# Score maxima from groups of four 32-row matmuls in a cross-attention and feed-forward kernel

### Which function is being tuned?

```python
qh = (q @ Wq.T).reshape(N, S_, HEADS, HEAD_DIM).transpose(0, 2, 1, 3)
kh = (k @ Wk.T).reshape(N, S_, GROUPS, HEAD_DIM).transpose(0, 2, 1, 3)
vh = (v @ Wv.T).reshape(N, S_, GROUPS, HEAD_DIM).transpose(0, 2, 1, 3)
...
score = jnp.einsum('bhqd,bhkd->bhqk', qh, kh) / math.sqrt(HEAD_DIM)
attn = jax.nn.softmax(score, axis=-1)
out = jnp.einsum('bhqk,bhkd->bhqd', attn, vh)
...
x = x + _L0_xattn_ref(_layernorm(x, axis=-1), ctx_2048, ctx_2048, ...)
x = x + _L0_ffn_ref(_layernorm(x, axis=-1), ...)   # (gelu(x @ w0) * (x @ w1)) @ w2, in fp8
```

### What does the change do?

The score matmul of 128 rows by 512 columns becomes two matmuls of 32 rows by 256 columns, which read the keys themselves (khl) and need no masked copy. Four of them form a group. A group fills both banks of a pair, with the two sides (two sets of 32 rows) in different banks, and one maximum reads both banks (1,024 elements in a row). A pair of batches now has eight groups; the first goes to banks T0 and T1 and all others to A0 and A1. Two groups are issued in slots 17 and 18, then one in each of the first six feed-forward units, ahead of the unit's second run of matmuls. The masked copy, its DMA, its first filling on ScalarE and its zeroing on GpSimd go.

```diff
--- before.py
+++ after.py
...
-SBANKS = 2 * HPG
+SGROUPS = HPG
+NSG = NB * SGROUPS
...
-S_EARLY = {True: {16: 1, 17: 1, 18: 2}, False: {15: 1, 16: 1, 17: 1, 18: 2}}
-M_EARLY = {True: {17: 1, 18: 1}, False: {16: 1, 17: 1, 18: 1}}
-EARLY_BANK = {True: ("T0", "T1"), False: ("G1", "T0", "T1")}
+S_EARLY = {17: 1, 18: 1}
+M_EARLY = {18: 1}
+S_UNITS = {4: (2, 2, 1, 1), 8: (1, 1, 1, 1, 1, 1, 0, 0), 12: (0,) * 12}
...
+def early_group(q, i, g):
+    return q > 0 and i == 0 and g == 0
...
-    seq += [(("S", 0, 0, s), name) for s, name in enumerate(("O0", "O1", "A0", "A1", "G0", "G1", "O0", "O1"))]
+    for g, name in enumerate("OAGO"):
+        seq += pair(("S", 0, 0, g), name)
...
-            keys += [("X", q, 0), ("X", q, 1), ("Q", q, 0), ("Q", q, 1)]
-            keys += [("S", q, i, s) for i in range(NB) for s in range(SBANKS) if not early_bank(q, i, s)]
-    seq += [(key, f"A{n % 2}") for n, key in enumerate(keys)]
+            seq += [(("X", q, 0), "A1"), (("X", q, 1), "A0"), (("Q", q, 0), "A1"), (("Q", q, 1), "A0")]
+            for i in range(NB):
+                for g in range(SGROUPS):
+                    seq += pair(("S", q, i, g), "T" if early_group(q, i, g) else "A")
...
-        kmask = sb("kmask", [P, PAIRS, 2, TOK], F32R)
...
+        def group_banks(q, i, g):
+
+            return pairs[BANK_AT["S", q, i, g, 0][0]]
...
-            def mask_k(q):
-                sp.wait_ge(k_hi, 2 * (q + 1))
-                sp.wait_ge(s_done, TILES * q)
-                for hp in range(PAIRS):
-                    rows = slice(32 * hp, 32 * hp + 32)
-                    sp.dma_start(kmask[rows, hp, :, :].bitcast(F32), khl[rows, 0, :, :].bitcast(F32)).then_inc(k_masked, 16)
...
-            def scores(q, i, s):
-                j, half = divmod(s, 2)
-                if i == 0 and s == 0:
-                    pe.wait_ge(*((k_masked, 16 * PAIRS * q) if q else (k_masked_first, 1)))
...
-                name = early_bank(q, i, s)
-                if name == "G1":
-                    pe.wait_ge(x2T_ok, NB * (q - 1))
-                elif name:
-                    pe.wait_ge(phi_ok, TILES * q - 1 + int(name[1]))
+            def scores(q, i, g):
+
+                jp, half = divmod(g, 2)
+                if i == 0 and g == 0:
+                    pe.wait_ge(k_hi, 2 * (q + 1))
+                if i == 0 and half == 0:
+                    pe.wait_ge(q_hi, 2 * q + jp + 1)
+                if early_group(q, i, g):
+                    pe.wait_ge(phi_ok, TILES * q)
                 else:
-                    take_bank("S", q, i, s)
-                pe.matmul(bank_of("S", q, i, s)[:, :], cq[:, 0, j, tok(i)], kmask[:, 2 * half:2 * half + 2, :, tok(i)],
-                          start=True, stop=True).then_inc(s_done, 1)
+                    for side in range(2):
+                        take_bank("S", q, i, g, side)
+                for jj in range(2):
+                    for side in range(2):
+                        rows = slice(64 * half + 32 * side, 64 * half + 32 * side + 32)
+                        mm = pe.matmul(bank_of("S", q, i, g, side)[:, jj * TOK:jj * TOK + TOK],
+                                       cq[rows, 0, 2 * jp + jj, tok(i)], khl[rows, 0, :, tok(i)], start=True, stop=True)
+                mm.then_inc(s_done, 1)
...
                 elif not chain_in_e(b):
                     pe.wait_ge(phi_ok, TILES * (p + 1) - 1)
                     if p + 1 < NP:
-                        pe.wait_ge(max_ok, early_done(p + 1, "T0"))
+                        pe.wait_ge(max_ok, early_done(p + 1))
...
-                    if part and p + 1 < NP:
-                        pe.wait_ge(max_ok, early_done(p + 1, "G1"))
...
-                    for s in range(per * k, per * k + per):
-                        if s % per == per // 2:
-                            up(p, k, 1)
-                        if s >= early:
-                            scores(q, *divmod(s, SBANKS))
+                    for g in range(early, early + S_UNITS[ups][k]):
+                        scores(q, *divmod(g, SGROUPS))
+                    early += S_UNITS[ups][k]
+                    up(p, k, 1)
...
-            def mask_first():
-
-                act.wait_ge(zeroed, 1)
-                act.wait_ge(k_hi, 2)
-                for hp in range(PAIRS):
-                    rows = slice(32 * hp, 32 * hp + 32)
-                    ins = act.copy(kmask[rows, hp, :, :], khl[rows, 0, :, :].bitcast(F32))
-                ins.then_inc(k_masked_first, 1)
...
-                dve.tensor_reduce(dst[:, :, 2 * half:2 * half + 2, j].rearrange("p a r -> p r a"),
-                                  bank_of("S", q, i, s)[:, :].rearrange("p (r a k) -> p r a k", r=2, a=2),
+                dve.tensor_reduce(dst[:, :, 2 * half:2 * half + 2, 2 * jp:2 * jp + 2].rearrange("p a r j -> p r j a"),
+                                  group_banks(q, i, g)[:, :, :].rearrange("p r (j a k) -> p r j a k", j=2, a=2),
                                   AX_X, ALU.max, negate=True).then_inc(max_ok, 1)
...
                     if p and k == 0:
                         out_lo(c_b)
                     if q < NP and k == 0:
-                        for s in range(early, sum(S_EARLY[first].values())):
-                            maxima(q, 0, s)
-                        early = sum(S_EARLY[first].values())
+                        for g in range(early, sum(S_EARLY.values())):
+                            maxima(q, 0, g)
+                        early = sum(S_EARLY.values())
...
-                    for s in range(per * k, per * k + per):
-                        if s % per == per // 2 and k:
-                            product(u0 + k - 1)
-                            act_fp8(u0 + k - 1)
-                        if s >= early:
-                            maxima(q, *divmod(s, SBANKS))
-                    if not per and k:
+                    for g in range(early, early + S_UNITS[ups][k]):
+                        maxima(q, *divmod(g, SGROUPS))
+                    early += S_UNITS[ups][k]
+                    if k:
                         product(u0 + k - 1)
                         act_fp8(u0 + k - 1)
...
-            pool.memset(kmask[:, :, :, :].bitcast(F32), 0.0).then_inc(zeroed, 1)
```

More of the change, by code:

```diff
@@ L100, in chain_in_e, with pair @@
     return b == 0 or (b % NB == 1 and b < BATCHES - 1)
-def early_bank(q, i, s):
-    names = EARLY_BANK[q == 1]
-    return names[s] if q and i == 0 and s < len(names) else None
+def early_group(q, i, g):
+    return q > 0 and i == 0 and g == 0
 def bank_sequence():
+    def pair(key, name):
+        return [(key + (side,), f"{name}{side}") for side in range(2)]
     seq = [(("X", 0, 0), "G0"), (("X", 0, 1), "G1"), (("K", 0), "A0"), (("V", 0), "A1"),
            (("Q", 0, 0), "T0"), (("Q", 0, 1), "T1")]
-    seq += [(("S", 0, 0, s), name) for s, name in enumerate(("O0", "O1", "A0", "A1", "G0", "G1", "O0", "O1"))]
+    for g, name in enumerate("OAGO"):
+        seq += pair(("S", 0, 0, g), name)
     seq += [(("M", 0, 0), "T0")]
-    seq += [(("S", 0, 1, s), name) for s, name in enumerate(("A0", "A1", "G0", "G1", "A0", "A1", "G0", "G1"))]
-    keys = []
+    for g, name in enumerate("AGAG"):
+        seq += pair(("S", 0, 1, g), name)
     for p in range(NP):
@@ L118, in bank_sequence @@
         if q < NP:
-            keys += [("K", q), ("V", q)]
-        keys += [("M", p, 1)]
+            seq += [(("K", q), "A0"), (("V", q), "A1")]
+        seq += [(("M", p, 1), "A0")]
         if q < NP:
-            keys += [("X", q, 0), ("X", q, 1), ("Q", q, 0), ("Q", q, 1)]
-            keys += [("S", q, i, s) for i in range(NB) for s in range(SBANKS) if not early_bank(q, i, s)]
-    seq += [(key, f"A{n % 2}") for n, key in enumerate(keys)]
+            seq += [(("X", q, 0), "A1"), (("X", q, 1), "A0"), (("Q", q, 0), "A1"), (("Q", q, 1), "A0")]
+            for i in range(NB):
+                for g in range(SGROUPS):
+                    seq += pair(("S", q, i, g), "T" if early_group(q, i, g) else "A")
     at, last, in_front = {}, {}, {}
@@ L199, in xattn_ffn_kernel @@
         rstd2 = sb("rstd2", [P, NB], F32)
-        bank = [ctx.enter_context(nc.psum_tensor(f"bank{i}", [P, D], F32)) for i in range(8)]
-        A, T, O, G = bank[0:2], bank[2:4], bank[4:6], bank[6:8]
+        pairs = {name: ctx.enter_context(nc.psum_tensor(f"banks_{name}", [P, 2, D], F32)) for name in "ATOG"}
+        A, T, O, G = ([pairs[name][:, n, :] for n in range(2)] for name in "ATOG")
         bank_named = {f"{name}{n}": pair[n] for name, pair in (("A", A), ("T", T), ("O", O), ("G", G)) for n in range(2)}
@@ L209, in xattn_ffn_kernel @@
         b_in = sem("b_in")
-        k_masked, k_stacked, k_masked_first = sem("k_masked"), sem("k_stacked"), sem("k_masked_first")
+        k_stacked = sem("k_stacked")
         q_stacked = [sem(f"q_stacked{h}") for h in range(PAIRS)]
@@ L213, in xattn_ffn_kernel @@
         stored = [sem(f"stored{r}") for r in range(RING)]
-        parity_ok, filled, consts, sel_in, zeroed, ident8_ok = (
```

(90 more changed lines are left out.)

### What does the profiler show before the change?

One profiled execution on the slowest core, in us unless ns is written; L12 is line 12 of the kernel. 1 busy time (PEld: TensorE's weight loads), 2 busy tenths in 40 slices (PEclk: granted clock), 3 DMA queues, 4 the chain that ended last, 5 costly groups with the idle time before them and its releaser, 6 DMA issues.

```text
span 459.9 us, 11765 instructions
## 1 busy us (share of the span) xinstructions
PE 427.0 (93%) x4620; PEld 344.6 (75%) x4620; DVE 330.0 (72%) x689; ACT 314.6 (68%) x578; POOL 237.2 (52%) x226
## 2 busy tenths in 40 slices
PE   7857969989999999999999999999999999889997
PEld 7736847756887779877887878877887788547973
DVE  4776587957887678966797588876797588465542
ACT  6848875977469746977479746977479745884541
POOL 5577962798029911695029911694039900692000
PEclk9988889989999999999999999999999999999999
DMA  8898869263801461035502551045402260000001
GB/s 278 297 252 290 253 197 277 84 193 87 206 4 47 141 154 33 2 93 154 123 4 50 161 125 38 11 112 151 101 3 58 61 157 9 1 24 24 2 25 47
DMA packets 21239, 49.79 MB, mean 108 GB/s; under 512 B 4672, under 2 KB 5184, under 8 KB 21184
## 3 DMA queue, kind: packets, MB, share of 16 engines
q1 hardware_dynamic: 20862, 48.24, 36.5%
q10 hardware_dynamic: 322, 0.80, 0.7%
HBM read 23.86 MB, written 4.19 MB: 61 GB/s over the span
## 4 chain that ended last, share of the span: by engine, by line
PE 64%; DVE 12%; POOL 10%; ACT 5%; issue 5%; DMA 2%; ACTq 1%; POOLq 0%; DVEq 0%
PE bank L640 19%; PE bank L660 9%; POOL plo L1264 7%; PE bank L441 6%; PE bank L442 6%; PE bank L443 6%; PE bank L518 5%; PE bank L551 5%; DVE mneg L1060 4%; PE bank L476 3%; PE bank L569 2%; PE bank L571 2%; DVE osum L1073 1%; DMA qs<-cq 1%; POOL xr L1272 1%
## 5 line engine op out<-in xcount | busy, mean ns | idle before, releaser
L1264 POOL TENSOR_TENSOR plo<-p,phi 128x512 f16<-128x512 f32 x128 | 152.4, 1211 | 46.5 <-ACT phi L836 46.1
L640 PE MATMUL bank<-x2T,wgate 128*128 128x128 fp8e4 x2048 | 129.9, 220 | 0.5 <-ACT x2T L848 0.4
L640 PEld LDWEIGHTS bank<-x2T,wgate 128*128 128x128 fp8e4 x2048 | 116.8, 98 | 14.0 <-issue 5.3
L1060 DVE TENSOR_REDUCE mneg<-bank 128x4 fp32r<-128x512 f32 x128 | 85.1, 686 | 21.0 <-PE bank L518 20.6
L833 ACT ACTIVATE p<-bank 128x512 f32<-128x512 f32 x128 | 77.6, 606 | 21.8 <-PE bank L551 19.6
L836 ACT ACTIVATE phi<-bank 128x512 f16<-128x512 f32 x128 | 77.6, 606 | 0.0
L859 ACT CAST ff<-bank 128x512 bf16<-128x512 f32 x64 | 37.5, 585 | 52.8 <-PE bank L640 52.8
L660 PE MATMUL bank<-wlin,act 128*128 128x512 fp8e4 x256 | 73.1, 381 | 0.0
L551 PE MATMUL bank<-qs,ks 98*128 98x512 f32 x128 | 54.8, 428 | 6.9 <-DMA qs<-cq 2.9
L855 ACT ACTIVATE gate<-bank 128x512 bf16<-128x512 f32 x64 | 38.2, 597 | 32.2 <-PE bank L640 31.2
L518 PE MATMUL bank<-kmask,cq 128*128 128x512 f32 x128 | 57.3, 479 | 0.8 <-ACT cq L815 0.7
(11 more groups left out here) (113 smaller groups left out, 811.4 us busy)
## 6 DMA issues: line engine op xcount, KB each, us to landing
qs<-cq SPq DMA_DIRECT2D x90, 128.0 KB, 2.4
stage<-in_w SPq DMA_DIRECT2D x14, 512.0 KB, 5.6
ks<-khl SPq DMA_DIRECT2D x96, 64.0 KB, 2.0
cin<-in_ctx SPq DMA_DIRECT2D x8, 512.0 KB, 4.2
xr<-in_x SPq DMA_DIRECT2D x16, 256.0 KB, 4.2
out<-xr SPq DMA_DIRECT2D x16, 256.0 KB, 2.5
xr<-in_w SPq DMA_DIRECT2D x6, 512.0 KB, 5.8
raw_g<-in_w SPq DMA_DIRECT2D x4, 512.0 KB, 5.9
```

What stands on the lines that cost most here:

```text
L640: mm = pe.matmul(out[:, h * SEQ:(h + 1) * SEQ], wgate8[:, UH * v + h, kk, part, :], x2T[:, b % NB, kk, :], start=kk == 0, stop=kk == KT - 1)
L1060: dve.tensor_reduce(dst[:, :, 2 * half:2 * half + 2, j].rearrange("p a r -> p r a"), bank_of("S", q, i, s)[:, :].rearrange("p (r a k) -> p ...
L1264: pool.tensor_tensor(plo[:, e % PBUF, :], p32[:, e % P32BUF, :], phi[:, e % PBUF, :], ALU.subtract).then_inc(plo_ok, 1)
```

### How long did it take before?

| | before |
|---|---|
| time, median of 2 runs | 466.51 us (465.16 to 467.86) |
| time of the profiled execution | 462.03 us |
| its span | 459.9 us |
| TensorE (PE) busy | 427.0 us, 93% |
| VectorE (DVE) busy | 330.0 us, 72% |
| ScalarE (ACT) busy | 314.6 us, 68% |
| GpSimd (POOL) busy | 237.2 us, 52% |
| coarse score matmuls, L518, x128 | 57.3 us, mean 479 ns |
| maxima, L1060, x128 | 85.1 us, mean 686 ns |

### What did the forecast say?

TensorE was taken to bound the kernel; a 2.6 us stop less 1.9 us saved costs 0.7 us a pair, 4 us over six, pair 0 loses about 2 us, the prologue returns some 5 us: 467 us, range 455 to 477.

### Did it help?

Run time went up by 12.9%.

The kernel became slower: 527.78 us (median of 11 runs, 520.09 to 535.41) beside 463.78 us before (median of 10). In some executions of one and the same kernel the clock is lower and the time over 1.5% above the fastest: the ratio of 1.1294, with a 95% interval of 1.1237 to 1.1351, leaves those out, and the medians do not. The profiled execution spans 522.8 us beside 459.9 us, 62.9 us more.

What follows compares the result with a forecast made beforehand.

Steps and rivals of the forecast that it cites:

- The saving on TensorE: Coarse score matmuls: 16 taking 5.1 us a pair become eight groups taking about 3.2 us, saving 1.9 us a pair.
- The price of unit 0: First feed-forward unit: TensorE, ready for the third group, waits for the second group's maximum on VectorE, 2.6 us a pair.
- the sum for a pair: TensorE in each pair: stop of 2.6 us less saving of 1.9 us, a loss of 0.7 us, 4 us over six pairs.
- the only other outcome that I worked out: Matmuls overlap fully, second maximum comes in time: 2.5 us a pair and prologue gained, 449 us; over 2% faster: chance 0.27.
- The 5 us that I gave back in the prologue: Prologue: half as many maxima operations and no first masking give back some 5 us.
- 2 us for the first pair: Pair 0: with two groups in one unit, it loses about 2 us.

### Why was the prediction wrong?

I forecast 467 us and no change; it took 528 us.

- The saving on TensorE was nearly right. I put a group of four 32-row matmuls at 0.4 us and the saving at 1.9 us a pair; a group took 0.44 us beside 0.64 us for the two large matmuls that it replaces, 1.6 us a pair. With 128-row matmuls in the same groups a group took 0.56 us, so the sides overlap in part. The Trainium skill, in "TensorE: Matmul & The Clock Gate", section "Part 3: Packing small matmuls — row/col tiling", says that matmuls on different row tiles run at once; the 0.12 us agrees in kind; full overlap of the two sides would spare two of four starts at 0.12 us, so 0.24 us, an estimate from the spacing of the projections' matmuls.
- The price of unit 0, the first feed-forward unit, was nearly right by chance, its place was not. I counted one stop of 2.6 us at the third group, which waits for the maximum of the second. There were two, 2.2 us ahead of the transpose of the attention output, whose bank the first group's maximum frees at 239.97 us, and 0.9 us at the third group: 3.1 us. The forecast did not speak of the transpose's wait at all.
- The step that failed is the sum for a pair, a stop of 2.6 us less a saving of 1.9 us: I took TensorE's path in unit 0 and let every other wait and the clock stay as they were; the only other outcome that I worked out was a faster one. The sum gave a loss of 0.7 us a pair; it was 9.3 us (55.7 us in six pairs). In the kernel before, units 0 and 1 held no coarse score matmul; the change puts a group in each. In unit 1 VectorE stands before the maximum of a group whose scores TensorE issues only behind the output projection, and the product and the residual stand behind it: the residual began 2.88 us after the projection's last matmul had begun, beside 0.50 us before. So the second norm comes late and TensorE stops twice more in unit 3, 1.7 us a pair. Standing still then lowered the clock, which I had read as 1.00 and kept so: the mean over six pairs was 0.91.
- The 5 us that I gave back in the prologue, ahead of the first attention stage, did not come: the first matmul of the attention stage began at 29.20 us, beside 29.34 us before. Ahead of the six pairs, where I had a gain of 3 us (5 us less 2 us for the first pair), 7.2 us were lost.

The main cause of the slowdown is where the groups and their maxima stand in the order of TensorE and VectorE: ahead of the transpose, in unit 0 and ahead of the residual they stop TensorE four times a pair. It is not the new form of the matmul. Six pairs took 357.9 us, beside 302.2 us before. With the first group moved out of the banks of the transpose and none in unit 0, they took 335.0 us; with the residual ahead of one maximum as well, 315.1 us; with one GpSimd addition moved as well, 310.0 us at a clock of 1.00. These three moves change only the order and the places of the work, and bring back 47.9 of 55.7 us, with the 32-row matmuls and the two-bank maxima all in place. Some 5.5 us of that (an estimate) are two passes of the second norm on VectorE that took 4.73 us each beside GpSimd's work, with a stop of 2.6 us of TensorE behind each; the changed kernel has them in its six pairs and the last variant has none; the third move, worth 5.1 us, touches nothing that the change had touched. With the 128-row matmuls put back and the order kept, 2.5 us came back (355.3 us, a single run). The two-bank maximum on one pair of banks was not undone by itself; with it in place 7.8 us are left in the six pairs of the best variant, and TensorE waits there for 5.3 us for such a maximum, six times 0.9 us.

The low clock is a consequence with a price of its own: with the stops filled by matmuls whose results are thrown away, and every wait kept, the mean clock was 0.99 and the six pairs took 347.7 us. That is about 10 us, or some 16 us if the profiles had as many passes of 4.73 us (an estimate from 2.8 us for each), although 0.09 of 357.9 us would be 32 us. That a faster TensorE waits longer at the same places is my reading of the difference and was not shown; the shares of the clock and of the stops cannot simply be added up. What of the last 13 us between the best of these variants and the kernel before could be had by a still better order was not tried.

### What carries over to other kernels?

When an operation on a second engine becomes fewer and longer, look at what stands in front of it and behind it in that engine's order, and at when each bank that it frees is asked for; the sum of its busy time hardly moved here (85.1 us to about 78 us) and said nothing. A clock read in a kernel that hardly stops (here 1.00, with TensorE busy for 49.55 of 50 us) need not hold once it does: stops of 0.8 to 2.2 us were often followed by 3.5 to 10 us at 1.2 GHz, and 29.7 us more of standing still went with 55.7 us more of time. So price a new stop above its length, and test the price by filling the stop. Before changing the form of the work back, undo the order first: three moves brought back 47.9 us, the form 2.5 us.

### What did the runs show of the hardware that was not expected?

The second norm's pass on VectorE, 512 numbers to fp8, took 0.55 us in the feed-forward units, with GpSimd idle, 1.37 us in most attention stages, with GpSimd at work, and 4.73 us twice within the six pairs of the changed kernel, while GpSimd ran five low parts (the softmax weights less their 16-bit form) in 5.80 us without a gap. In the kernel before it never took 4.73 us; in the variants it did so none to four times, and each time TensorE stood still for 2.6 us behind it. The 3.36 us between the last two are about three low parts of 1.16 us, and VectorE did nothing else meanwhile. The Trainium skill, in "SBUF — State Buffer", section "Who interferes with whom", says that the two engines share a pair of ports, that VectorE contends for it in its two-port modes, which a tensor_scalar such as this pass can enter, and that the one that comes second is then blocked for the whole of the other's operation. That the pass runs in such a mode is not shown here; its 1.37 us fits one operation of 1.16 us ahead of it. Why four of them sometimes go ahead of the waiting pass is open: a pass of 1.37 us (at 227.76 us) and one of 4.73 us (at 288.75 us) both began 0.06 us after the first low part.

After the stops of the changed kernel the clock fell to 1.2 GHz, sometimes for about 10 us (239.5 to 249.5 us) and sometimes for about 3.5 us (259.5 to 263.0 us). With the groups moved and the residual ahead of the maximum, a pair with a stop of 2.6 us and one of 0.9 us kept a clock of 1.00 throughout. What decides between these was not tried.
